# A small vision tower on eight cores: weight loads are issued only when the load three places ahead has arrived

### What does this kernel compute?

```python
h = tok(x)                                  # layer norm, 768 -> 192, layer norm
h = concatenate([cls, h], axis=1)           # 65 tokens
h = h + taylor_attention(layernorm(h))      # 12 heads of 16, feature map [1, q, q x q]
h = h + t5_encoder(layernorm(h))
h = h + attention_with_196_extra_tokens(layernorm(h))
h = h + moe(layernorm(h))                   # shared expert + 8 experts of 192x192, top 2

def t5_encoder(h):                          # 4 layers, 12 heads of 64, hidden 768
    for i in range(4):
        nx = t5_layer_norm(h, ln1[i])
        q, k, v = nx @ attn_q[i], nx @ attn_k[i], nx @ attn_v[i]
        h = h + (softmax(q @ k.T + bias) @ v) @ attn_o[i]
        nx = t5_layer_norm(h, ln2[i])
        y = relu(nx @ ffn_wi[i]) @ ffn_wo[i]
        if i in (1, 3):
            y = y + moe_ffn(nx, gate_w, moe_w1, moe_w2)   # 8 experts 192 -> 768 -> 192, top 2
        h = h + y
    return t5_layer_norm(h, ln_f)
```

### What was edited?

SyncE's loop over the weight loads gets one more wait: before it issues load k, from the fourth on, it waits on the semaphore of the slot of load k - 3, until that load has arrived in full. The wait for the last use of load k - 20 stays as it is. Order, sizes and parts of the loads do not change, nor does any other engine's program.

```diff
 RING = 20
+IN_FLIGHT = 3
...
                 if k >= RING:
 
                     sp.wait_ge(*last_use(k - RING))
+                if k >= IN_FLIGHT:
+
+                    sp.wait_ge(s_w[(k - IN_FLIGHT) % RING], ARRIVED[LOADS[k - IN_FLIGHT]])
                 if name == "a_o":
                     sp.wait_ge(c_v, 1)
                 for dst, src in sources(name, ring[:, k % RING, :]):
                     sp.dma_start(dst, src).then_inc(s_w[k % RING], 16)
```

### What did one profiled run look like?

The page is one execution under the profiler, slowest core; times in us unless marked ns, Lnnn a source line. Parts: engine busy times, 40 slices in busy tenths (PEclk is TensorE's granted clock), DMA queues, the critical chain, the costliest instruction groups (busy, mean ns, idle before and its releaser), DMA issues.

```text
span 270.6 us, 7704 instructions; the slowest of 8 cores (266.1 to 270.6 us)
## 1 busy us (share of the span) xinstructions
PE 252.3 (93%) x2951; PEld 212.6 (79%) x2951; DVE 94.0 (35%) x298; ACT 82.1 (30%) x208; POOL 59.3 (22%) x102
## 2 busy tenths in 40 slices
PE   7799987899699999999999999999999989999995
PEld 7788973698258899999847974889999976689774
DVE  3336224434432521211363336353121134422351
ACT  2134123322232413221242333242322251252360
POOL 8100045113411032311340153003231403000010
PEclk9999999999779999999999999999999999999999
DMA  6899989999924839989553954442930000000000
GB/s 126 249 224 213 238 213 257 263 365 313 331 79 140 206 95 242 235 214 336 199 176 90 262 184 169 139 126 57 313 102 2 1 2 0 2 2 0 2 4 15
DMA packets 27091, 41.84 MB, mean 155 GB/s; under 512 B 11920, under 2 KB 19216, under 8 KB 27056
## 3 DMA queue, kind: packets, MB, share of 16 engines
q1 hardware_dynamic: 26912, 41.16, 54.0%
q10 hardware_dynamic: 144, 0.20, 0.2%
HBM read 41.25 MB, written 0.10 MB: 153 GB/s over the span
## 4 chain that ended last, share of the span: by engine, by line
PE 77%; DVE 6%; issue 6%; DMA 3%; POOL 2%; ACT 2%; SPq 0%; DVEq 0%; ACTq 0%; POOLq 0%
PE bank L1308 75%; DMA ring<-in_weights 3%; PE bank L1594 2%; POOL big L638 2%; DVE big L1084 1%; DVE sm L1095 1%; ACT big L797 1%; ACT class_P L814 0%; DVE mx L1090 0%; POOL ug_next L606 0%; ACT rstd L705 0%; ACT rstd L707 0%; DVE xn L965 0%; PE bank L1828 0%; DVE class_P L1125 0%
## 5 line engine op out<-in xcount | busy, mean ns | idle before, releaser
L1308 PE MATMUL bank<-big,ring 128*128 128x130 f32 (+3 forms) x668 | 66.6, 278 | 0.2
L1308 PEld LDWEIGHTS bank<-big,ring 128*128 128x128 f32 (+1 forms) x668 | 60.8, 169 | 4.7 <-issue 2.8
L1308 PE MATMUL bank<-xn,ring 128*128 128x130 f32 (+1 forms) x384 | 35.2, 279 | 0.0
L1308 PEld LDWEIGHTS bank<-xn,ring 128*128 128x128 f32 (+1 forms) x384 | 33.4, 189 | 1.0
L1308 PE MATMUL bank<-ug,ring 128*128 128x130 f32 (+1 forms) x288 | 30.8, 287 | 0.5 <-DVE ug L1047 0.5
L671 POOL TENSOR_TENSOR big<-big 128x390 f32<-128x390 f32 x16 | 17.7, 1117 | 60.6 <-ACT big L851 31.8
L1308 PEld LDWEIGHTS bank<-ug,ring 128*128 128x128 f32 (+1 forms) x288 | 26.5, 189 | 3.7 <-issue 1.5
L1173 DVE TENSOR_TENSOR big<-big 128x390 f32<-128x390 f32 x16 | 12.1, 766 | 42.5 <-ACT big L851 35.7
L1308 PE MATMUL bank<-mean_of 128*128 128x128 f32 x150 | 24.4, 307 | 1.6 <-DVE in_half L916 1.6
L851 ACT ACTIVATE big<-bank 128x390 f32<-128x390 f32 x32 | 13.8, 501 | 36.4 <-PE bank L1308 36.4
L1308 PEld LDWEIGHTS bank<-mean_of 128*128 128x128 f32 x150 | 21.1, 214 | 3.7 <-issue 2.8
(11 more groups left out here) (222 smaller groups left out, 294.0 us busy)
## 6 DMA issues: line engine op xcount, KB each, us to landing
ring<-in_weights SPq DMA_DIRECT2D x43, 576.0 KB, 7.3
ring<-in_weights SPq DMA_DIRECT2D x16, 384.0 KB, 6.6
ring<-in_weights SPq DMA_DIRECT2D x5, 480.0 KB, 4.6
ring<-in_weights SPq DMA_DIRECT2D x8, 288.0 KB, 4.8
ring<-in_weights SPq DMA_DIRECT2D x9, 192.0 KB, 4.5
ring<-in_weights SPq DMA_DIRECT2D x10, 96.0 KB, 5.2
ring<-in_weights SPq DMA_DIRECT2D x12, 48.0 KB, 4.8
ring<-in_weights SPq DMA_DIRECT2D x1, 292.0 KB, 2.7
```

The costliest lines, as they stand in the source:

```text
L1308: return pe.matmul(dst, lhs, rhs, start=start, stop=stop)
```

### How fast was the old version?

| | |
|---|---|
| time, median of 3 | 273.82 us (273.72 to 279.71) |
| the profiled execution | 272.15 us, span of its slowest core 270.6 us |
| spans of the 8 cores | 266.1 to 270.6 us |
| PE / PEld busy | 252.3 us (93%) / 212.6 us (79%) |
| DVE / ACT / POOL busy | 94.0 / 82.1 / 59.3 us |
| weight queue (q1) | 41.16 MB, 54.0% of the 16 DMA engines' span |
| SyncE waits for PE (a slot's last use) | 105.4 us in 37 waits |

### What was expected?

The prediction took PE's own work to bound the kernel. From 273.8 us it took 0.4 (start) and 0.6 (stop and clock), added 0.2 (added waits), giving 273.0 us, range 270.6 to 275.2.

### Did it help?

Run time went up by 1.2%.

The kernel after takes 274.40 us (median of 20, 272.65 to 276.68). Its ratio to the kernel before is 1.0121, 95% interval 1.0088 to 1.0155: 1.2% slower. The plain median of the kernel before over 20 executions measured beside these is 275.86 us; it lies above that of the kernel after, and the ratio leaves out the disturbed executions, those over 1.5% above their kernel's fastest among them.

What follows compares the result with a forecast made beforehand.

Steps and rivals of the forecast that it cites:

- Weights are not what the engines wait for: Whole kernel: PE waits for a weight load once, 1.5 us at the start; later matmuls find their tiles in the ring.
- Three loads in flight is what the queue holds anyway, so the waits only move a stall: While the ring fills: 232 GB/s times 7.3 us is 1.7 MB, three loads; queue stall becomes semaphore stall, nearly no rate lost.
- the added waits: Weight loads: a possible gap after a landing before the next load is under way; +0.2 us in the sum.
- a gain of 0.6 us: PE's wait at 69.9 us and the clock behind it: -0.6 us, from a one in five chance of about 3 us.
- finely cut loads: First 50 us: small or finely cut loads leave the queue unfilled, weights come late, PE waits some 4 us more: 278 us.
- A little less time at the start, 0.4 us: PE's 1.5 us wait at the start: first load shares the queue with fewer others; -0.4 us in the sum.
- The stop near 70 us may shrink, and spare some cores the clock's fall behind it: PE's 2.5 us wait at 69.9 us, in heavy weight traffic: a shorter backlog may gain part of it and spare some cores.

Runs made afterwards that it cites:

- the repeated changed kernel: The changed kernel measured again, unaltered, as base for follow-up runs: 273.32 us (median of 11), ratio to the kernel before 1.0092 (1.0038 to 1.0147).

### Why was the prediction wrong?

The prediction expected 273.0 us, a little faster than 273.8 us, and gave 270.6 to 275.2 us. The time, 274.4 us, lies in the range; the direction was wrong, the ratio to the kernel before is 1.0121 (1.0088 to 1.0155), 1.2% slower. That the number came near is luck: what made it up was not in the sum.

**The main cause.** The waits hold back the first loads, the weight stream runs some 2 to 5 us late from 13 us on, and a 16 KB packet of PE's own instructions meets another part of the stream. Counted from the instruction of PE 256 before the one that needs it, at about 22 us, the packet starts after 2.1 to 4.0 us on the 8 cores, against 0.8 to 2.9 us in the kernel before. PE stops in the first attention, before the same matmul on all 8 cores (0.46 to 2.48 us; before, 3 of 8 and 1.00 us at most), and on three cores the granted clock falls to its lower level, 0.50, for 10 us and more (mean of 30 to 40 us: 0.50 to 0.58). The slowest core lost 2.5 us in the stop and 5.1 us by the clock. The proof is the same kernel with the weight loads held from about 18 to 25.5 us, so that the queue is nearly empty when the code packet is asked for: on all 8 cores the packet started after 0.5 to 0.6 us, no core stopped there, and the kernel took 269.74 us against 273.32 us. And the wait for five early loads alone, without the other 67, gave 274.79 us.

**"Weights are not what the engines wait for": right.** With the value weights of the first layer and all behind them held to 25.5 us, PE waited for none of them; the kernel became faster.

**"Three loads in flight is what the queue holds anyway, so the waits only move a stall": wrong at the start, and the step that failed.** The step took the loads for ones of 576 KB. The fourth load is eight small DMAs, and behind the wait for the first load they left the queue nearly empty: 40 GB/s from 13.0 to 15.5 us where it had been 216 (one core of each kernel). In the sum the added waits stood as +0.2 us; by the ratio, an estimate, the change cost some 3 us, through PE's stop and the clock behind it, for which the sum had no loss, only a gain of 0.6 us. The prediction named finely cut loads as the way to a slower kernel, but had PE wait for late weights, at 278 us. PE did not wait for them: its one wait for weights on each core was for the first load, near 10 us, for 0.6 to 2.1 us, against 0 to 2.1 us before.

**"A little less time at the start, 0.4 us": did not come.** The matmul that waits for the first weights starts at 9.95 to 10.40 us on the cores after; before at 9.38 to 10.62 us.

**"The stop near 70 us may shrink, and spare some cores the clock's fall behind it": right, but a small term.** On seven cores each, that stop went from 1.4 to 2.75 us before to 0.8 to 1.9 us after, and the clock fell behind it on four cores before and on two after. What the sum left out is that the same stop can arise elsewhere. The prediction saw a wait of 2.5 us without a releaser and a lower clock behind it on one core and not on another, and asked only whether it would get shorter; it did not ask what PE was waiting for, nor where else that was due within the heavy stream.

**What stays open.** Which part of the backlog delays the code packet. In the stretch before it the bytes are alike (0.48 and 0.51 MB), the packets eight times fewer and larger (1,518 and 186, one core of each kernel), so larger packets ahead would fit. The Trainium skill, "DMA: Bandwidth & Descriptors", section "Queues, rings and completion order", says that an engine goes round its queues by whole packets of several descriptors and finishes one before it turns to the next queue. By that rule, the trace agrees in direction on these two cores: fewer, larger transfers ahead, and a later code packet. Others do not fit: with the waits on the later loads alone, one core had 524 packets of together 0.58 MB in that stretch and its code packet started at 23.17 us, another 783 of together 0.54 MB and started at 28.42 us. No run changed the packet size alone. Nor is it shown why, with the first loads free, that second core waited 4.95 us, or why in the kernel before with the weights held one core's packet started 2.0 us after it was asked for, with no weights under way since 20.6 us.

How far the kernel before is free of the loss is open too. Of 20 executions of it beside the repeated changed kernel, 14 had a core with a mean granted clock of 0.981 or less, mostly one or two cores; of the changed kernel, 10 of 11, mostly two to five cores; with the hold, none of 10. The plain medians of the first two, 274.42 and 273.32 us, stand the other way round than the ratio, 1.0092. So the change makes the loss regular; whether it costs time in the mean of all executions, these runs leave open. In the kernel before with the hold alone it was 1 of 10, against 12 of 13 without. Where the clock fell in the executions without a trace is not shown.

### What carries over to other kernels?

An idle time of PE with no releaser, inside a run of equal matmuls and at the same instruction on every core that has it, was here a wait for code; suspect that first, and look for the packet of the instruction queue that ends 1 to 2 us before PE goes on. Then ask in which part of the weight stream it falls before moving that stream. Where short matmuls use up 256 instructions in some 4 us, as here, try leaving the queues quiet when the packet is asked for: one wait on SyncE made the kernel before 0.8% faster (ratio 0.9917), and the changed kernel 0.7% faster than the kernel before (0.9931). And a limit on loads in flight counts loads, not bytes: check it where the loads are small or cut into many parts.

### What did the runs show of the hardware that was not expected?

- A code packet of 16 KB waits behind the weights. With the weights held it started 0.5 to 0.6 us after PE had reached the instruction 256 before the one that needs it (8 cores of the changed kernel; 0.5 to 2.0 us on those of the kernel before), with the weights flowing 0.6 to 4.1 us after, once 6.3 us. PE stopped for up to 2.5 us, once 4.95 us, though the instruction queue moves only 0.39 MB of 41.85 MB.
- Of 16 cores with a stop of 1.27 us or more near 26 us (in the changed kernel, its second profile and the one with five early waits), 14 had a granted clock under 1.00 from 30 to 40 us, 11 of them 0.50 to 0.66. On core 6 of the changed kernel that cost 5.1 us, the stop itself 2.5 us. In these three, and in the kernel before, it stayed at 1.00 in that window after stops of 1.00 us or less; but with the waits on the later loads alone one core fell to 0.50 from 26.6 to 30.0 us, behind a stop of 0.37 us.
